# An expert's rows turned on TensorE between the units of the expert before it, in place of transposing transfers

**Trace summary.** How to read it: one execution, slowest core, us unless ns; L and a number is a source line. 1 busy time by engine, 2 the same in 40 slices (tenths; PEclk the granted TensorE clock), 3 DMA queues, 4 the chain that set the end, 5 groups by cost and what they waited for, 6 DMA issues and landing times.

```text
span 1262.2 us, 20083 instructions; the slowest of 8 cores (1243.3 to 1262.2 us)
## 1 busy us (share of the span) xinstructions
PE 1035.4 (82%) x6947; PEld 562.2 (45%) x7040; DVE 496.1 (39%) x1138; ACT 438.9 (35%) x581; POOL 333.3 (26%) x516
## 2 busy tenths in 40 slices
PE   5766889968889889998999439993999999999810
PEld 2443434424444344444444227561756657565400
DVE  2463221736336654366316612220222222224775
ACT  5775640146651376613431111110111112121126
POOL 2231340414313343234431221110101011003664
PEclk9887999979899999999999759996999999999965
DMA  9997999999964999559948269998989889832437
GB/s 185 190 159 146 159 162 251 208 239 174 176 116 85 192 138 171 103 93 178 180 83 170 67 124 177 185 215 170 168 174 170 177 170 171 171 70 87 138 94 281
DMA packets 114379, 200.96 MB, mean 159 GB/s; under 512 B 45522, under 2 KB 53842, under 8 KB 112224
## 3 DMA queue, kind: packets, MB, share of 16 engines
q0 software_dynamic: 58768, 142.79, 67.0%
q1 hardware_dynamic: 55504, 56.79, 15.7%
HBM read 262.86 MB, written 40.89 MB: 241 GB/s over the span
## 4 chain that ended last, share of the span: by engine, by line
PE 52%; DMA 16%; issue 9%; DVE 8%; SPq 5%; POOL 4%; ACT 4%; another core or an unknown queue 1%; DVEq 0%; POOLq 0%; ACTq 0%
PE pr L501 13%; PE pg L610 9%; PE pu L610 9%; PE pob L624 9%; PE pr L517 6%; DMA w1s<-W1p 6%; SPq L1328 5%; DMA w2s<-W2p 3%; PE ps L477 2%; DMA kqp<-x0f 2%; PE pv L536 2%; DMA og<-os,rowi 1%; DMA x0s<-x 1%; POOL inv L1144 1%; ACT ep L662 1%
## 5 line engine op out<-in xcount | busy, mean ns | idle before, releaser
L501 PE MATMUL pr<-yt,w1s 128*128 128x512 bf16 x851 | 215.6, 396 | 38.2 <-DMA w1s<-W1p 21.8
L517 PE MATMUL pr<-w2s,h 128*128 128x512 bf16 x996 | 226.8, 381 | 2.8 <-DMA w2s<-W2p 0.9
L517 PEld LDWEIGHTS pr<-w2s,h 128*128 128x128 bf16 x1024 | 97.6, 98 | 116.6 <-issue 6.5
L501 PEld LDWEIGHTS pr<-yt,w1s 128*128 128x128 bf16 x888 | 81.6, 101 | 145.2 <-issue 69.8
L956 DVE TENSOR_TENSOR a<-sg,pu 128x320 bf16<-128x320 bf16 x128 | 62.3, 486 | 196.6 <-ACT sg L707 196.6
L707 ACT ACTIVATE sg<-pg 128x320 bf16<-128x320 f32 x128 | 55.9, 437 | 240.1 <-PE pu L610 240.1
L647 ACT ACTIVATE h<-pr,b1s 128x512 bf16<-128x512 f32 x128 | 87.7, 685 | 114.8 <-PE pr L501 114.8
L662 ACT ACTIVATE e<-ps,shiftc 128x1024 bf16<-128x1024 f32 x105 | 116.7, 1111 | 31.4 <-PE ps L477 30.2
L764 DVE TENSOR_TENSOR e<-e,msk 128x512 bf16<-128x512 bf16 (+1 forms) x105 | 38.7, 370 | 174.3 <-ACT e L662 174.2
L1162 POOL DMA_DIRECT2D w1s<-W1p x111 | 63.6, 574 | 138.6 <-PE pr L501 111.0
L624 PE MATMUL pob<-e2b,a 128*128 128x512 bf16 x312 | 70.8, 385 | 24.6 <-ACT osb L713 20.7
(11 more groups left out here) (138 smaller groups left out, 1252.7 us busy)
## 6 DMA issues: line engine op xcount, KB each, us to landing
w1s<-W1p POOLq DMA_DIRECT2D x111, 256.0 KB, 9.0
e1a<-w1tt POOLq DMA_DIRECT2D x32, 512.0 KB, 12.6
e1b<-w1tt POOLq DMA_DIRECT2D x32, 512.0 KB, 14.1
xs<-ub SPq DMA_DIRECT2D x4, 2560.0 KB, 52.8
os<-osb SPq DMA_DIRECT2D x40, 256.0 KB, 4.9
x0s<-x SPq DMA_DIRECT2D x18, 512.0 KB, 9.2
w2s<-W2p POOLq DMA_DIRECT2D x16, 512.0 KB, 20.4
x0s<-b POOLq DMA_DIRECT2D x16, 512.0 KB, 10.4
```

Source lines behind the costliest of these rows:

```text
L501: ins = pe.matmul(k.pr[q % 2][:], w1[:, 128 * kc:128 * kc + 128], k.yt[:, kc, :], start=(kc == 0), stop=(kc == FC - 1))
L517: ins = pe.matmul(k.pr[d % 2][:], k.h[:, jc, 128 * j:128 * j + 128], k.w2s[:, jc, 512 * nb:512 * nb + 512], start=(jc == 0), stop=(jc == 31))
```

**Starting point.**

| core 0, the slowest of the profiled execution | value |
|---|---|
| time of the profiled execution | 1263.39 us |
| its span (8 cores: 1243.3 to 1262.2) | 1262.2 us |
| TensorE matmuls busy over the span | 1035.4 us (82%) |
| expert 0: 752 to 808 us, TensorE busy, clock | 54.68 us, 0.95 |
| expert 1: 808 to 883 us, TensorE busy, clock | 54.16 us, 0.86 |
| expert 2: 883 to 935 us, TensorE busy, clock | 51.89 us, 1.00 |
| experts 3 to 5, 52 us each, TensorE busy, clock | 51.90 us, 1.00 |
| 738 to 752 us, before expert 0: TensorE busy, clock | 4.90 us, 0.50 |
| DMA engines' busy share in experts 2 to 5 | 0.92 to 0.96 |

**Task.**

```python
logits = t @ Wg.T + bg
probs = softmax(logits)
topw, topi = top_k(probs, 2)
topw = topw / topw.sum(-1)
for e in range(8):                      # w1[e]: 2048 x 1024, w2[e]: 1024 x 1024
    gate, up = split(t @ w1[e].T, 2)
    a = silu(gate) * up
    acc += combine[:, e] * (a @ w2[e].T)
x = layernorm(x + acc)
```

**Patch.** The transposing transfers go. All 40 tiles of rows come by plain transfers on SyncE's queue into a ring of four tiles, `xrow`, and TensorE turns each by eight transposes, into one of two PSUM buffers `px` that share their banks with `pob`. ScalarE copies the even tiles to `xt`, VectorE the odd ones. Three tiles of expert 0 are turned before its first unit; its other two and expert 1's five stand behind units of expert 0. In experts 1 to 6 the five tiles of the next expert stand behind units 2, 5, 8, 11 and 14. As `xrow` takes the place of `u2` (the last two spilled tiles), these are read back in expert 6 and no longer in expert 1. The SyncE queue issues, for each expert, the row loads of the next expert and then the expert's own output stores.

```diff
+        self.xrow = put("xrow", [128, 4, D], BF16, rows)
...
+TURNED_AT = [{1: 3, 3: 4, **{5 + 2 * i: 5 + i for i in range(NST)}}]
+TURNED_AT += [{2 + 3 * i: NST * e + NST + i for i in range(NST)} for e in range(1, NE - 1)] + [{}]
+
+def wait_turned(k, engine, n):
+    engine.wait_ge(k.turn_even, (n + 1) // 2)
+    if n > 1:
+        engine.wait_ge(k.turn_odd, n // 2)
...
 def tensor_experts(k):
     pe = k.nc.tensor
...
+    for n in range(3):
+        tensor_rows(k, pe, n)
     for e in range(NE):
         b = e % 2
-        if e:
-            pe.wait_ge(k.d_xt[b], 16 * ((e + 1) // 2))
         for h in range(2):
+            if e == 0:
+                wait_turned(k, pe, 5 if h else 3)
+            elif h == 0:
+                wait_turned(k, pe, NST * (e + 1))
...
                 ins.then_inc(k.gated, 1)
+                if u % 16 in TURNED_AT[e]:
+                    if e:
+                        pe.wait_ge(k.out_left, NST * e)
+                        pe.wait_ge(k.out_right, NST * e)
+                    tensor_rows(k, pe, TURNED_AT[e][u % 16])
         for st in range(NST):
             n = NST * e + st
             if st == 0:
...
+                if e + 1 < NE:
+                    wait_turned(k, pe, NST * (e + 2))
...
+def tensor_rows(k, pe, n):
+    pe.wait_ge(k.d_row[n % 4], 16 * (n // 4 + 1))
+    if n >= 2:
+        pe.wait_ge(k.turn_odd if n % 2 else k.turn_even, n // 2)
+    for kc in range(FC):
+        ins = pe.transpose(k.px[n % 2][:, 128 * kc:128 * kc + 128], k.xrow[:, n % 4, 128 * kc:128 * kc + 128], k.idb[:])
+    ins.then_inc(k.turned, 1)
...
 def scalar_experts(k):
...
+            n = TURNED_AT[e].get(u % 16, 1)
+            if n % 2 == 0:
+                scalar_rows(k, act, n)
...
 def vector_experts(k):
...
+            n = TURNED_AT[e].get(u % 16, 0)
+            if n % 2:
+                vector_rows(k, v, n)
...
 def gpsimd_experts(k):
...
         if e == 1:
-            for t in range(SPILL):
+            for t in range(4):
+                g.dma_start(out=k.u(t), in_=spilled(k, t)).then_inc(k.d_back, 16)
+        if e == NE - 2:
+            g.wait_ge(k.turned, NST * NE)
+            for t in range(4, SPILL):
                 g.dma_start(out=k.u(t), in_=spilled(k, t)).then_inc(k.d_back, 16)
...
 def sync_experts(k):
...
+    for n in range(NST):
+        sync_rows(k, sp, n)
     for e in range(NE):
         if e + 1 < NE:
-            if e:
-                sp.wait_ge(k.gated, 16 * e)
-            sp.dma_start_transpose(out=k.xt[:, (e + 1) % 2, :, :], in_=bass.AP(
-                k.xs.tensor, (e + 1) * CAP * D, [[D, CAP], [1, D]])).then_inc(k.d_xt[(e + 1) % 2], 16)
+            for n in range(NST * (e + 1), NST * (e + 2)):
+                sync_rows(k, sp, n)
         for n in range(NST * e, NST * e + NST):
             sp.wait_ge(k.out_left, n + 1)
             sp.wait_ge(k.out_right, n + 1)
...
+def sync_rows(k, sp, n):
+    if n >= 4:
+        sp.wait_ge(k.turned, n - 3)
+    sp.dma_start(out=k.xrow[:, n % 4, :], in_=table_tile(k.xs, *divmod(n, NST))).then_inc(k.d_row[n % 4], 16)
```

More of the change, by code:

```diff
@@ L373, in semaphores @@
         self.counted = sem("counted")
-        self.first_turned = sem("first_turned")
+        self.turned = sem("turned")
         self.gated = sem("gated")
@@ L384, in semaphores @@
         self.second_weight = sem("second_weight")
-        self.first_even = sem("first_even")
+        self.turn_even = sem("turn_even")
         self.silued = sem("silued")
@@ L412, in semaphores @@
         self.split = sem("split")
-        self.first_odd = sem("first_odd")
+        self.turn_odd = sem("turn_odd")
         self.acted = sem("acted")
@@ L438, in semaphores @@
         self.d_e = [[sem(f"d_e{b}_{g}") for g in range(FC // 2 + 1)] for b in range(2)]
-        self.d_first = [sem(f"d_fr{i}") for i in range(NST)]
-        self.d_xt = [sem(f"d_xt{i}") for i in range(2)]
+        self.d_row = [sem(f"d_row{i}") for i in range(4)]
         self.d_os = [sem(f"d_os{i}") for i in range(3)]
@@ L581, in tensor_turn, with table_tile, turned_cols @@
     return ins
+def table_tile(table, e, st):
+    return bass.AP(table.tensor, (CAP * e + 128 * st) * D, [[D, 128], [1, D]])
+def turned_cols(k, e, st):
+    return ((k.xt[:, e % 2, :, 128 * st:128 * st + 128], 0, 128),)
+TURNED_AT = [{1: 3, 3: 4, **{5 + 2 * i: 5 + i for i in range(NST)}}]
[4 more added lines that the diff above has]
+        engine.wait_ge(k.turn_odd, n // 2)
 def tensor_experts(k):
     pe = k.nc.tensor
[L586 to L595, removed]
+    for n in range(3):
+        tensor_rows(k, pe, n)
     for e in range(NE):
         b = e % 2
-        if e:
-            pe.wait_ge(k.d_xt[b], 16 * ((e + 1) // 2))
         for h in range(2):
+            if e == 0:
+                wait_turned(k, pe, 5 if h else 3)
+            elif h == 0:
+                wait_turned(k, pe, NST * (e + 1))
             for g in range(FC):
@@ L626, in tensor_experts @@
                 ins.then_inc(k.expert_out, 1)
-def first_row(k, st):
-    return bass.AP(k.a, 1024 * st, [[FC * CAP, 128], [1, D]])
+def tensor_rows(k, pe, n):
[5 more added lines that the diff above has]
+    ins.then_inc(k.turned, 1)
 def scalar_front(k):
@@ L697, in scalar_experts @@
     act = k.nc.scalar
[L698 to L701, removed]
+    scalar_rows(k, act, 0)
+    scalar_rows(k, act, 2)
     for e in range(NE):
@@ L713, in scalar_experts, with scalar_rows @@
             act.activation(k.osb[:, n % 3, 0:512], k.pob[0][:], AF.Copy, bias=0.0, scale=1.0).then_inc(k.out_left, 1)
+def scalar_rows(k, act, n):
+    act.wait_ge(k.turned, n + 1)
+    parts = turned_cols(k, *divmod(n, NST))
+    for out, at, cols in parts:
+        ins = act.activation(out, bass.AP(k.px[0], at, [[1024, 128], [128, FC], [1, cols]]), AF.Copy, bias=0.0, scale=1.0)
+    ins.then_inc(k.turn_even, 1)
 def vector_front(k):
@@ L943, in vector_experts @@
     v = k.nc.vector
[L944 to L947, removed]
+    vector_rows(k, v, 1)
     vector_split(k, v)
@@ L986, in vector_experts, with vector_rows @@
         vector_finish(k, v, t)
+def vector_rows(k, v, n):
+    v.wait_ge(k.turned, n + 1)
+    parts = turned_cols(k, *divmod(n, NST))
+    for out, at, cols in parts:
+        ins = v.tensor_copy(out, bass.AP(k.px[1], at, [[1024, 128], [128, FC], [1, cols]]))
+    ins.then_inc(k.turn_odd, 1)
 def vector_sum(k, v, i):
@@ L992, in vector_sum @@
     x = k.u(t)
-    if i == 0:
-        v.wait_ge(k.d_back, 16 * SPILL)
+    if i in (0, 8):
+        v.wait_ge(k.d_back, 16 * (SPILL if i else 4))
     v.wait_ge(k.d_og[t % 8], 32 * (t // 8 + 1))
@@ L1183, in gpsimd_experts @@
     g = k.nc.gpsimd
-    for st in range(NST):
-        g.wait_ge(k.d_first[st], 16)
+    for st in range(4):
+        g.wait_ge(k.d_row[st], 16)
     for b in range(FC + 2):
@@ L1320, in sync_experts @@
             sp.wait_ge(k.d_scat[r][q], 16 * (NT // 2))
-    for st in range(NST):
-        sp.dma_start(out=first_row(k, st), in_=bass.AP(k.xs.tensor, 128 * st * D, [[D, 128], [1, D]])
-                     ).then_inc(k.d_first[st], 16)
+    for n in range(NST):
+        sync_rows(k, sp, n)
     for e in range(NE):
         if e + 1 < NE:
-            if e:
-                sp.wait_ge(k.gated, 16 * e)
-            sp.dma_start_transpose(out=k.xt[:, (e + 1) % 2, :, :], in_=bass.AP(
-                k.xs.tensor, (e + 1) * CAP * D, [[D, CAP], [1, D]])).then_inc(k.d_xt[(e + 1) % 2], 16)
+            for n in range(NST * (e + 1), NST * (e + 2)):
+                sync_rows(k, sp, n)
         for n in range(NST * e, NST * e + NST):
@@ L1332, in sync_experts @@
             sp.wait_ge(k.out_right, n + 1)
-            sp.dma_start(out=bass.AP(k.os.tensor, 128 * n * D, [[D, 128], [1, D]]), in_=k.osb[:, n % 3, :]
-                         ).then_inc(k.d_os[n % 3], 16)
+            sp.dma_start(out=table_tile(k.os, e, n % NST), in_=k.osb[:, n % 3, :]).then_inc(k.d_os[n % 3], 16)
+def sync_rows(k, sp, n):
+    if n >= 4:
+        sp.wait_ge(k.turned, n - 3)
+    sp.dma_start(out=k.xrow[:, n % 4, :], in_=table_tile(k.xs, *divmod(n, NST))).then_inc(k.d_row[n % 4], 16)
 def sync_end(k):
```

**Effect.** Slower: a run takes 5.4% more time than it did.

The changed kernel is slower: the ratio of its time to that of the kernel before is 1.054, 95% interval 1.034 to 1.074. Its four runs took 1330.33 to 1350.59 us, median 1341.51 us; the profiled execution took 1336.45 us. (Ratios, here and in the experiments, leave out slow runs, most of them with one die at a lower clock: two of the four of before that went with this ratio, the changed kernel's of 1350.59 us, and two of the four of the second experiment, 1378.31 and 1387.98 us.)

The account below looks back on a forecast made before the run. TensorE was taken as the limit in the expert stage. Terms: -20.7 - 2 + 19 + 9 + 3, about 8 us slower than the profiled 1263 us, so 1271 us, range 1248 to 1294.

Parts of the forecast that it names:

- the landing time of the row load: First row load of an expert, behind the preceding expert's last output store: taken from same-size stores, 7.3 us.
- The wait itself: TensorE waiting for the first row load: 1 to 2 us in experts 1 to 6, 9 together, some 3 more in expert 1.
- the strongest way to slower: Row loads landing 12 us after issue in five experts, 32.9 us in expert 1: about 60 us of waits, 1319 us.
- The margin of 6.5 us: Between an expert's first row load being issued and TensorE wanting it: 6.5 us, after three units.
- the clock: Transposes between the units, priced at full clock: about 0.5 us a tile, from 1.01 us at clock 0.50.
- The 20.7 us of standing still in expert 1: TensorE's wait for ScalarE's eviction of an output tile: nearly all of 20.7 us goes with the transposing transfer.
- The transposes: On TensorE between the units: 37 tiles of eight transposes, about 0.5 us each, add 19 us.
- The start: Before expert 0: it begins after three turned tiles and not five, some 2 us earlier.

Follow-up runs that it names:

- the second experiment: The changed kernel with GpSimd's two 1024 KB weight loads held until the next expert's first tile is turned: 1273.30 us profiled, 1269.97 us in a second run.
- e2b: Not a run: a buffer in the kernel before, target of GpSimd's load from w2r at 883.41 us; no time or ratio of its own.
- e2a: Not a run: a buffer in the kernel before, target of GpSimd's load from w2r at 935.50 us; no time or ratio of its own.

**Why the prediction was wrong.**

**The main cause.** The changed kernel is 5.4% slower because TensorE waits, in each of experts 1 to 6, for the first row load of the next expert's tiles: 64.0 us in all on the slowest core of the profiled execution, and some 13 us more in which the transposes and units behind each wait run at the lower clock. The load is issued behind the last output store of the preceding expert, some 5 us before TensorE wants it, and at that moment GpSimd issues two weight loads of 1024 KB. The queues trade packets one for one (72 and 72 in 4 us), the weights' packets are four times as large (8.2 against 2.1 KB) and take some eight times as long, and the row load lands after 13 to 17 us. With the loads issued ahead of the stores and nothing else touched, the waits were gone and the kernel took 0.990 of the time before (interval 0.986 to 0.995). With the loads left in place and the two weight loads held back, the row loads landed in about 4 us, the waits of experts 2 to 6 were gone, and the kernel took 1270 and 1273 us in two runs, where that of before had a median of 1274. Either of the two takes nearly all of the loss away, so the loss needs both the late issue and the burst beside it.

**The step that failed** was the landing time of the row load. The prediction took it from output stores of the same size, 7.3 us under the weights' traffic, let TensorE want the load 6.5 us after its issue, and so came to 1 to 2 us of waiting in each expert, 12 us in all with the spilled tiles' reads. The row load landed after 13 to 17 us, and the waits measured 64.0 us, five times as much. The wait itself was named, and the strongest way to slower put it at 60 us, though the terms given for it, 12 us after issue in five experts and 32.9 us in one less 6.5 us each, add up to 54. The margin of 6.5 us too was only some 5 us, as the row load, behind the last store, is issued 1.5 to 1.9 us after the next expert's first unit has begun. Size was the wrong likeness. Stores leave in the middle of the output tiles, when the smaller column groups' loads are coming in (3.6 KB a packet: 399 packets, 1.44 MB, from 933 to 948 us). The row loads leave about 1 us after the two largest loads of an expert (947.99 after 947.17 us), both being released by the end of the same output tile. That was to be read in the kernel before: SyncE's transposing transfers start at 884.23 and 936.28 us, and the timeline of GpSimd has

```profile
883.41 1.05 POOL L1168 DMA_DIRECT2D e2b<-w2r  x2 [39.16 <-PE pob L624]
...
935.50 1.16 POOL L1168 DMA_DIRECT2D e2a<-w2r  x2 [16.73 <-PE pob L624]
```

**A term left out:** the clock. The prediction priced the turned tiles at full clock and the waits at their length alone. In the wait of expert 3 the granted clock fell to 0.50, and behind all six waits, of 7.7 to 12.1 us, the tile's transposes took 1.01 us in place of 0.45 and the next units ran slow: about 2 us behind each wait, 13 us in all.

**Terms that were right.** The 20.7 us of standing still in expert 1 went (0.28 us is left), and with the transposing transfers kept and only the spilled tiles' reads moved away 10.5 to 16.0 us of it stayed over the eight cores, so more than half of it was the transfer's. The transposes cost 0.45 us a tile at full clock, 17 us for 37 tiles, where 19 was forecast. The start: five tiles took 8.5 us (743.99 to 752.47 us) and three take 6.2 us (748.41 to 754.61 us), the 2 us forecast. With the waits taken out, these terms alone give 17 - 21 us, and with the loads issued early the stage of experts 0 to 6 was 4.9 us shorter than before. The idea of the change was worth that little; the rest was the place of a load in a queue. The kernel before with its six spilled tiles read late, and its transposing transfers kept, has a stage of 379.1 to 384.1 us over the eight cores, no longer than the 384.4 to 385.5 us of the change with its loads issued early.

The Trainium skill, "TensorE: Matmul & The Clock Gate", section "Wait — 56ns, not 53.3ns?", gives 55.6 ns from one 128-column matmul to the next at full clock; the eight transposes of a tile in 0.45 us are 56 ns each, which agrees.

**What to carry to other kernels.**

A load that feeds the limiting engine is to be timed by what else is issued in the same microseconds, and not by the median of another transfer of its size: look for the event that releases it and for what else that event releases. With a ring of buffers, issue the next loads as soon as a buffer is free, ahead of stores that stand in the same program order. When a wait appears, count the slow clock behind it as part of its price.

**What was not expected of the hardware.**

Transfers on SyncE's and GpSimd's queues shared the DMA engines by packets and not by bytes, so that the queue with small packets got little: beside the weights a row load moved 2.1 KB for each 8.2 KB of theirs. The same exchange fits the kernel before's odd transfer of 63.81 us, though no run took the weights away from it. Its DMA queues on core 0, from 818 to 828 and from 840 to 852 us:

```profile
q0 software_dynamic: 292, 1.46, 94.0%
q1 hardware_dynamic: 292, 0.08, 12.9%
...
q0 software_dynamic: 827, 3.00, 91.8%
q1 hardware_dynamic: 826, 0.21, 11.4%
```

The transposing transfer moves in packets of 0.21 MB / 826 = 254 bytes, one for each weight packet of 3.6 to 5 KB. As long as weights kept coming, from 809 to past 864 us, it got 0.08 to 0.21 MB in 10 to 12 us; in experts 2 to 6, where the weight loads pause, it took 16.6 to 18.8 us. Why the weights ran without a pause just there was not tried; the trace has the loads of experts 1 and 2 landing in 19 to 37 us in the stretch before it, 750 to 808 us, with the DMA engines' share at 1.04.
